# A two-layer decoder: tokens sorted by expert into 39 single-expert tiles, and the closing LayerNorm as steps of the last MLP bodies

## The edit

The expert stage routes all 16 tiles at once. VectorE works out for each token's two choices a slot, so that each expert's tokens fill whole tiles of 128 rows; 32 token-expert tiles and up to seven for rounding make 39, each of one expert. GpSimd gathers each tile's tokens by index from a copy in DRAM; TensorE transposes and multiplies them; the expert's number is loaded into a register of each engine, and VectorE copies that expert's `W1` to a buffer. The products go to DRAM; then GpSimd gathers each token's two rows, and VectorE adds them with the gates and normalises. In `stage_l1_ffn` the last layer's four bodies get two steps, "sum" and "end", and a store of a sequence each; `stage_final` is gone.

```diff
-def stage_moe(nc, shared, w):
+def stage_moe(nc, shared, w, rows, expert_rows):
...
+    J = T * TOP_K + E - 1
+    JW = J + 1
+    RING, YRING = 8, 4
...
+        @block.sync
+        def _(sp):
+            sp.dma_start(rows.rearrange("(t p) d -> p t d", p=P), x_all[:]).then_inc(rows_saved, 16)
+            for j in range(J):
+                sp.wait_ge(y_ready, j + 1)
+                sp.dma_start(expert_rows[j * P:(j + 1) * P, :], y[:, j % YRING, :]).then_inc(y_saved[j % YRING], 16)
...
         @block.tensor
...
+            for b in range(NB):
+                for c in range(KC):
...
+                        mm = nc.tensor.transpose(ps.ap(key)[:, t * P:(t + 1) * P],
+                                                 x_all[:, b * TB + t, c * P:(c + 1) * P], ident[:])
...
+            nc.tensor.matmul(out, earlier[:], sel[:], start=True, stop=False, skip_group_check=True)
+            for t in range(T):
+                mm = nc.tensor.matmul(out[:, t + 1:, :], ones[:], sel[:, t:t + 1, :].broadcast_to([P, T - t, E]),
+                                      start=False, stop=t == T - 1, skip_group_check=True)
...
+            for i in range(TOP_K * T):
...
+                mm = nc.tensor.matmul(ps.ap("source")[:, 0:JW], is_row[:, i // 8 % 2, i % 8, :], is_tile[:, i, :],
+                                      start=i == 0, stop=i == TOP_K * T - 1)
...
+            turn(0)
+            for j in range(J + 1):
+                if j + 1 < J:
+                    turn(j + 1)
+                if j < J:
+                    key = ("h", j)
+                    pe.wait_ge(W1_ready, j + 1)
+                    wait_drained(pe, ("tr", j))
+                    wait_empty(pe, key)
+                    for ch in range(HC):
                         for c in range(KC):
+                            mm = nc.tensor.matmul(ps.ap(key)[:, ch * P:(ch + 1) * P],
+                                                  W1[:, j % 2, c, ch * P:(ch + 1) * P],
+                                                  gotT[:, j % 2, c * P:(c + 1) * P], start=c == 0, stop=c == KC - 1)
+                    mm.then_inc(ps.sem_filled(key), 1)
+                if j:
+                    key = ("o", j - 1)
+                    e = nc.tensor.value_load(expert_int[0:1, j - 1:j], min_val=0, max_val=E - 1)
...
+                    for c in range(HC):
+                        mm = nc.tensor.matmul(
+                            ps.ap(key)[:, 0:D], hT[:, (j - 1) % 2, c * P:(c + 1) * P],
+                            w["W2"][:, bass.ds(e, 1), c, :].rearrange("p e m -> p (e m)"),
+                            start=c == 0, stop=c == HC - 1)
...
         @block.scalar
...
+            for j in range(J + 1):
+                if j < J:
...
+                    nc.scalar.copy(gotT[:, j % 2, :], ps.ap(key)[:, 0:KC * P]).then_inc(ps.sem_drained(key), 1)
...
+                if j:
+                    key = ("h", j - 1)
+                    e = nc.scalar.value_load(expert_int[0:1, j - 1:j], min_val=0, max_val=E - 1)
...
+                    for c in range(HC):
+                        ins = nc.scalar.activation(hT[:, (j - 1) % 2, c * P:(c + 1) * P],
+                                                   ps.ap(key)[:, c * P:(c + 1) * P], ACT.Relu,
+                                                   bias=w["b1"][:, bass.ds(e, 1), c])
...
         @block.vector
...
+            def copy_W1(j):
+                e = nc.vector.value_load(expert_int[0:1, j:j + 1], min_val=0, max_val=E - 1)
+                nc.vector.tensor_copy(W1[:, j % 2], w["W1"][:, bass.ds(e, 1)].rearrange("p e c m -> p (e c) m")
+                                      ).then_inc(W1_ready, 1)
...
+            nc.vector.tensor_tensor(above[:], other, mine, ALU.is_gt)
+            chained(nc.vector.tensor_tensor(equal[:], other, mine, ALU.is_equal))
...
+            for j in range(J):
+                if j + 2 < J:
+                    wait_filled(dve, ("h", j))
+                    copy_W1(j + 2)
+                key = ("o", j)
+                e = nc.vector.value_load(expert_int[0:1, j:j + 1], min_val=0, max_val=E - 1)
+                if j >= YRING:
+                    dve.wait_ge(y_saved[j % YRING], 16 * (j // YRING))
+                wait_filled(dve, key)
+                nc.vector.tensor_tensor(y[:, j % YRING, :], ps.ap(key)[:, 0:D],
+                                        w["b2"][:, bass.ds(e, 1), :].rearrange("p e d -> p (e d)"),
+                                        ALU.add).then_inc(ps.sem_drained(key), 1)
+                wait_drained(dve, key)
+                dve.sem_inc(y_ready, 1)
...
+                        nc.vector.scalar_tensor_tensor(out=x, in0=got[:, at % RING, :],
+                                                       scalar=gates[:, k, b * TB + t:b * TB + t + 1], in1=x,
+                                                       op0=ALU.mult, op1=ALU.add).then_inc(summed, 1)
...
         @block.gpsimd
...
+            for j in range(J):
+                if j >= RING:
+                    wait_filled(pool, ("tr", j - RING))
+                nc.gpsimd.indirect_dma_start(
+                    got[:, j % RING, :], None, rows, bass.IndirectOffsetOnAxis(ap=source_int[:, j:j + 1], axis=0)
+                ).then_inc(landed[j % RING], 16)
+            wait_y_saved(pool, J)
...
+                    for k in range(TOP_K):
...
+                        nc.gpsimd.indirect_dma_start(
+                            got[:, at % RING, :], None, expert_rows,
+                            bass.IndirectOffsetOnAxis(ap=slot_int[:, col:col + 1], axis=0)
+                        ).then_inc(landed[at % RING], 16)
...
-def stage_l1_ffn(nc, shared, weights, before):
+def stage_l1_ffn(nc, shared, weights, before, out):
...
-                    4: [("tab", 1, 0)], 5: [("f2", -2, 2), ("f2", -2, 3)],
-                    7: [("xt", 1, 0), ("wo", 0, 0), ("xt", 1, 1), ("ln", -1)], 8: [("xn", -1)], 9: [("xnt", -1, 1)],
+                    4: [("tab", 1, 0)], 5: [("f2", -2, 2), ("f2", -2, 3)], 6: [("sum", -2)],
+                    7: [("xt", 1, 0), ("wo", 0, 0), ("xt", 1, 1), ("ln", -1)], 8: [("end", -2), ("xn", -1)], 9: [("xnt", -1, 1)],
...
+                if it - 2 >= ITS - NB:
...
+                    sp.wait_ge(last_ready, n + 1)
+                    sp.dma_start(out_tiles[:, tiles, :], x_all[:, tiles, :]).then_inc(stored, 16)
...
+                    elif kind == "sum":
...
+                        nc.vector.tensor_tensor(x, entering[:], x, ALU.add).then_inc(old_added, 1)
...
+                    elif kind == "end":
...
+                            ins = nc.vector.tensor_scalar(x, x, last_mv[:, t, 0:1], last_rstd[:, 1, t:t + 1],
+                                                          ALU.subtract, ALU.mult)
...
-        stage_final(nc, shared, scratch, out)
```

More of the change, by code:

```diff
@@ L226, in stage_l1_ffn @@
         hT = sb("hT", [P, HC, TB * P])
+        entering = sb("entering", [P, TB, D])
+        last_stat = sb("last_stat", [P, TB, 6])
+        last_mv = sb("last_mv", [P, TB, 2])
+        last_rstd = sb("last_rstd", [P, 2, TB])
         pads = sem("pads")
@@ L253, in stage_l1_ffn @@
         x_ready = sem("x_ready")
+        old_landed = sem("old_landed")
+        old_added = sem("old_added")
+        last_stat_ready = sem("last_stat_ready")
+        last_mv_ready = sem("last_mv_ready")
+        last_eps_ready = sem("last_eps_ready")
+        last_rstd_ready = sem("last_rstd_ready")
+        last_ready = sem("last_ready")
+        stored = sem("stored")
         N = G * TB
@@ L325, in present @@
         def present(step, it):
-            return 0 <= it + step[1] < ITS
+            j = it + step[1]
+            return 0 <= j < ITS and (step[0] not in ("sum", "end") or j >= ITS - NB)
         phases, ps = [], None
@@ L419, in one_body @@
                     copy_near(ps, it, 1, 1)
+                if it - 2 >= ITS - NB:
+                    n = it - 2 - (ITS - NB)
+                    tiles = slice(n * TB, (n + 1) * TB)
+                    if n + 1 < NB:
+                        load_old(n + 1)
+                    sp.wait_ge(last_ready, n + 1)
+                    sp.dma_start(out_tiles[:, tiles, :], x_all[:, tiles, :]).then_inc(stored, 16)
                 if b == 0 and has(("f1p", -1)) and has(("s", 0, 0)):
@@ L812, in _ @@
                             dve.sem_inc(x_ready, 1)
+                    elif kind == "sum":
+                        n = it + off - (ITS - NB)
+                        x = x_all[:, n * TB:(n + 1) * TB, :]
+                        dve.wait_ge(old_landed, (n + 1) * 16)
+                        for t in range(TB):
+                            wait_drained(dve, ps, ("f2", off, t), it)
+                        nc.vector.tensor_tensor(x, entering[:], x, ALU.add).then_inc(old_added, 1)
+                        dve.wait_ge(old_added, n + 1)
+                        for t in range(TB):
+                            ins = nc.vector.bn_stats(last_stat[:, t, :], x[:, t, :])
+                        ins.then_inc(last_stat_ready, 1)
```

(317 more changed lines are left out.)

238 lines of the change are left out of this document (35 added, 203 removed).

## The computation

```python
def _L0_ffn_ref(x, Wr, br, W1, b1, W2, b2):      # E = 8 experts, K = 2, hidden 512
    logits = jnp.einsum('btd,de->bte', x, Wr) + br
    topv, topi = jax.lax.top_k(logits, K)
    sel_mask = jax.nn.one_hot(topi, E, dtype=logits.dtype).sum(-2) > 0
    gates = jax.nn.softmax(jnp.where(sel_mask, logits, neg_inf), axis=-1)
    h = jax.nn.relu(jnp.einsum('btd,edh->bteh', x, W1) + b1)
    out = jnp.einsum('bte,bteh,ehd->btd', gates, h, W2)
    return out + jnp.einsum('bte,ed->btd', gates, b2)
...
x = _layernorm(x + _L0_ffn_ref(x, ...), axis=-1)
x = _layernorm(x + _L1_attn_ref(x, ...), axis=-1)
x = _layernorm(x + _L1_xattn_ref(x, ctx_1024, ctx_1024, ...), axis=-1)
x = _layernorm(x + _L1_ffn_ref(x, ...), axis=-1)  # six attention and MLP layers
```

## The kernel as it stood

| | |
|---|---|
| median of 3 runs | 4533.4 us |
| profiled execution, its time | 4530.23 us |
| its span | 4528.4 us |
| TensorE (PE) busy | 4319.2 us, 95% |
| VectorE (DVE) busy | 2929.5 us, 65% |
| ScalarE (ACT) busy | 2628.3 us, 58% |
| GpSimd (POOL) busy | 1169.0 us, 26% |
| mean granted TensorE clock | 0.986 of full speed |

### One profiled run, no edit

One profiled execution on the slowest core, in us unless ns is written; L12 is line 12 of the kernel. 1 busy time (PEld: TensorE's weight loads), 2 busy tenths in 40 slices (PEclk: granted clock), 3 DMA queues, 4 the chain that ended last, 5 costly groups with the idle time before them and its releaser, 6 DMA issues. The chain is left out here.

```text
span 4528.4 us, 86857 instructions
## 1 busy us (share of the span) xinstructions
PE 4319.2 (95%) x31280; PEld 2741.0 (61%) x31280; DVE 2929.5 (65%) x10319; ACT 2628.3 (58%) x6816; POOL 1169.0 (26%) x733
## 2 busy tenths in 40 slices
PE   8989998899998799999999999999999999999994
PEld 5556665566666466666666666666666666666663
DVE  3532222777778687777777777777777777777762
ACT  2222222666667476666666666666666666666661
POOL 1100000000000343333333333333333333333320
PEclk9999999999999899999999999999999999999997
DMA  4000001000000100111001110111011100111001
GB/s 166 21 1 0 0 0 54 1 2 18 15 18 2 55 20 20 49 27 31 25 16 48 35 28 20 49 29 34 20 49 28 31 25 19 44 42 27 15 15 40
DMA packets 82598, 128.90 MB, mean 28 GB/s; under 512 B 16028, under 2 KB 50832, under 8 KB 81808
## 3 DMA queue, kind: packets, MB, share of 16 engines
q1 hardware_dynamic: 82192, 123.55, 9.6%
HBM read 69.01 MB, written 4.19 MB: 16 GB/s over the span
## 5 line engine op out<-in xcount | busy, mean ns | idle before, releaser
L465 PE MATMUL psum<-f_wqkv,f_xsT 128*128 128x512 f32 x2304 | 1076.9, 595 | 3.6 <-ACT f_raw L612 2.0
L834 POOL TENSOR_TENSOR f_raw<-f_rot 128x512 f32<-128x512 f32 x384 | 488.7, 1273 | 1746.2 <-DVE f_rot L692 1746.2
L626 ACT ACTIVATE f_prob<-f_prob,f_nb,f_rq 128x128 f32<-128x128 f32 x1536 | 740.4, 488 | 20.2 <-DVE f_nb L740 19.3
L732 DVE CUSTOM_DVE_ANT_0 f_prob<-psum,f_band 128x128 f32<-128x128 f32 x1536 | 353.8, 286 | 418.0 <-PE psum L496 416.7
L465 PEld LDWEIGHTS psum<-f_wqkv,f_xsT 128*128 128x128 f32 x2304 | 401.1, 191 | 322.2 <-issue 318.3
L839 POOL TENSOR_TENSOR f_rn<-f_ss,f_half_pow 128x32 f32<-128x32 f32 x96 | 522.2, 5439 | 11.1
L562 PE MATMUL psum<-f_xnT,f_w 128*128 128x512 f32 x960 | 437.6, 595 | 1.8 <-ACT f_xnT L647 1.1
L592 ACT COPY f_pT<-psum 128x512 f32<-128x512 f32 x192 | 111.7, 582 | 478.9 <-PE psum L445 478.8
L610 ACT ACTIVATE f_sq<-psum 128x512 f32<-128x512 f32 x384 | 229.5, 598 | 259.0 <-PE psum L465 258.9
L755 DVE TENSOR_SCALAR f_prob<-f_prob,f_rs 128x128 f32<-128x128 f32 x1536 | 350.1, 291 | 13.8 <-DVE f_rs L749 0.3
L546 PE MATMUL psum<-f_wo,f_oT 128*128 128x256 f32 x1536 | 351.0, 381 | 5.8 <-ACT f_oT L640 2.2
(11 more groups left out here) (211 smaller groups left out, 7932.3 us busy)
## 6 DMA issues: line engine op xcount, KB each, us to landing
f_v_near<-f_v SPq DMA_DIRECT2D x168, 256.0 KB, 3.6
f_wqkv<-in_Wqkv SPq DMA_DIRECT2D x36, 512.0 KB, 5.7
w_moe_W<-in_L_ffn_W SPq DMA_DIRECT2D x2, 4096.0 KB
f_w<-in_W SPq DMA_DIRECT2D x12, 640.0 KB
f_wo<-in_Wo SPq DMA_DIRECT2D x6, 1024.0 KB, 6.4
f_xs<-x_all SPq DMA_DIRECT2D x24, 254.0 KB
h_mask_int<-in_mask_BxSxS_ik SPq DMA_DIRECT2D x16, 256.0 KB, 2.5
f_w<-in_W SPq DMA_DIRECT2D x6, 682.0 KB
```

The costliest lines, as they stand in the source:

```text
L465: mm = nc.tensor.matmul(ps.ap(step), xsT[:, c, t * P:(t + 1) * P], wqkv[:, c, i * HALF:(i + 1) * HALF], start=c == 0, stop=c == KC - 1)
L626: ex = nc.scalar.activation(pr, pr, ACT.Exp, bias=nb[:, t % 2, h:h + 1], scale=rq8[:, t, h:h + 1], accum_out=sums[:, t % 2, h:h + 1])
L732: red = nc.vector.tensor_tensor_reduce(prob[:, (4 * n + 2 * j + i) % 16, :], ps.ap(key)[:, j * P:(j + 1) * P], band[:, min(t, 1), :], 1.0, ...
L834: nc.gpsimd.tensor_tensor(raw[:, (4 * t + i) % 8, :], rot[:, n % 2, 0, :], rot[:, n % 2, 1, :], ALU.add).then_inc(rope_done, 1)
```

## Timing with the edit

The kernel now needs 4.9% less time.

The changed kernel takes 4309.4 us (median of 4, 4306.1 to 4311.8) beside 4531.9 us of the kernel before: ratio 0.9507, 95% interval 0.9494 to 0.952. That is 222 us less, where 258 were forecast, and inside the stated range of 4215 to 4350.

What follows compares the result with a forecast made beforehand. The prediction took TensorE to set the expert stage's time. From 4533 us it took 244 for that stage and 21 for the end, and added 7 for half-clock matmuls: 4275 us, range 4215 to 4350.

Steps and rivals of the forecast that it cites:

- Main cause: Expert stage, TensorE setting the time: 39 tiles multiplied instead of 128, stage from 481.5 to 237 us, a gain of 244.
- 2.2 us on TensorE: Each expert tile: ten operations of 128 columns at 0.13 us and four matmuls of 256 columns at 0.225 us.
- 3.0 us for the whole: Time taken for each expert tile, with VectorE's copy, add and two unpriced register loads beside TensorE; 117 us in all.
- The copy: VectorE's 1,024-column copy in each expert tile: about 1.1 us, by the 4.43 us for 4,096 columns.
- Routing and clock: Ahead of the tiles, routing as one serial chain, 45 us; after its idle time, matmuls at half clock, 7 us.
- Gathers and latencies: Behind the tiles: 32 GpSimd gathers at 1.9 us, 60 us in all; 15 us for latencies and the last normalisation.
- a gather of 6.5 us: Slower case: gathers pace the 39 tiles at 254 us and 32 take 208; about 4560 us, chance of slower 0.03.
- The tail: Kernel's end after the last residual add: 35.0 us become some 14 us for four tiles, a gain of 21.

## Looking back

### Why the prediction was right, with the price of a tile a fifth too small

**Main cause: right.** The kernel fell from 4531.9 to 4309.4 us because the expert stage, whose time TensorE sets, multiplies 39 single-expert tiles instead of 128. That was the forecast, though it left open whether VectorE would set the pace of the new tiles. The stage before spent 481.5 / 128 = 3.76 us on a tile; now a tile takes 3.74 us. 89 tiles fewer are about 335 us. Of these some 127 come back: 52 us of routing, 57 us of gathers with the last sums and normalisation, and about 18 us of filling, draining and passing on. The next stage starts 209.5 us earlier. That TensorE still sets the pace was shown from both sides: with half of the first product left out, a tile fell to 2.84 us and the kernel to 4277.7 us; with experts fixed in the program, without register loads and copies of `W1`, a tile stayed at 3.74 us and the kernel at 4307.1 us.

**The step that failed: "2.2 us on TensorE" for a tile, and 3.0 us for the whole.** The forecast counted matmuls of the source at the duration of one record of the trace. A float32 matmul is two records: the second product of the stage before has 512 matmuls in the source, and its group in the trace counts x1024:

```profile
L1423 PE MATMUL psum<-w_moe_W,m_hT 128*128 128x256 f32 x1024 | 239.3, 379 | 0.0
```

A transpose is one record. So a tile has 2 + 16 + 8 records: 0.38 + 1.95 + 1.89 us, whose ends overlap to 3.74. Against 3.0 us that is 0.74 x 39 = 29 us, four fifths of the 36 us by which the gain fell short. That the miss was not larger is luck: the forecast had raised 2.2 to 3.0 us for VectorE's copy, add and register loads, and these cost nothing, as TensorE was busy 120 of 120 us. The copy was priced at 1.1 us by an add of two operands (4.43 us for 4,096 columns); it took 0.69 us. The Trainium skill's page "FP8 and Floating Point Precision" (TensorE Precision Notes) says that true FP32 takes four passes through the array. By that rule, with one column a cycle, a matmul of 256 columns would take 4 x 256 / 2.4 GHz = 0.43 us, an estimate from the page; the trace comes near it, with 8 records in 1.89 us for four matmuls, 0.47 us each.

**Routing and clock: right in sum.** Forecast were 45 us of serial routing and 7 us for matmuls at half clock; 52 us were measured in this execution. The clock's share fell mostly inside the routing, not after it: the granted clock was 0.57 there. That the sum fits to a microsecond is luck, as the same routing took 58 us in two other executions, with the clock at 0.50.

**Gathers and latencies: two misses that cancel.** Forecast were 60 us for 32 gathers and 15 us for latencies and the last normalisation. GpSimd issued the gathers in 46.2 us (471.02 to 517.23), one every 1.25 us (0.95 us of work) with pauses between groups, and the first was added 2.8 us after its issue began. The last sums and normalisation took 11.0 us more, and the filling of the tiles and the two passages behind them about 18, together 29 instead of 15. The 39 gathers ahead of the products hid behind the tiles; a gather of 6.5 us, which would have made the kernel slower, did not occur.

**The tail: half of the account was missing.** A gain of 21 us was forecast for closing LayerNorm and store inside the last bodies. The end gave 25.4 us, but the bodies lost 10.4. The forecast put the steps of the three earlier sequences, about 5 us of VectorE each, at nothing without a reason; that VectorE is busy 65% on average is none, for the engines take the steps of a body in a fixed order. Three of TensorE's waits on VectorE in these bodies grew by 6.6 us together. Between the loads that mark the last three bodies lay 122.07 and 94.42 us before, and 126.37 and 99.07 us in the changed kernel. With the tail alone, on the old expert stage, the kernel took 4515.9 beside 4534.7 us, and these distances were 126.22 and 98.98 us; with the steps left out for three sequences, but their transfers kept, they were back at 122.10 and 95.05 us.

**Open:** 2.7 us of the lead are lost between the expert stage and the last bodies. 2.2 of them go between the next stage's first transfer and the MLP stage's first load of shifted tokens (`f_xs`): 916.1 us before, 918.3 after. Three other executions with the new expert stage took 915.7, 916.3 and 920.5 us there, so this lies within the spread between executions, and no cost of the change is shown.

### What to carry to other kernels

Check the count of a row against the count in the source before multiplying its mean by anything: here a factor of two between them said that one matmul is two records. A sparse form is priced as tiles saved times the tile's time on the engine that bounds both forms, less the serial stretches in which that engine stands still; here 335 less 127 us. Work put into an engine's idle share inside a pipelined body is not free: look at who waits for that engine there, and take the delay from the distance between two marks of the body.

### What the runs showed of the hardware

TensorE's clock in the routing differed between executions. In the changed kernel's profile the 16 router records at 263.39 us took 1.85 us, at the 2.4 GHz level (granted clock 1.00). Where half of the first product was left out, the same work took 3.42 us, and the granted clock was 0.50, the 1.2 GHz level, through the whole routing. First the changed kernel, then the other:

```profile
263.39 1.85 PE L1443 MATMUL psum<-w_moe_Wr,m_turned 128*128 128x8 f32 x16
...
262.28 3.65 PE L1462 MATMUL psum<-ident,x_all 128*128 128x128 f32 x16 [5.50 <-PEq L920]
265.72 3.42 PE L1443 MATMUL psum<-w_moe_Wr,m_turned 128*128 128x8 f32 x16
```

Ahead of both TensorE had stood idle 5.5 us, after a stage of short gaps. Routing up to the first gather took 52 us in the one and 58 us in the other, so profiles of this kernel can differ by 6 us for this reason alone; in the tiles the granted clock was 1.00 in both.
